# A mixture-of-experts block on one core: eight weight slots instead of six, chunk copies on ScalarE and GpSimd, bias rows of additional chunks by DMA

## The diff under test

There are eight slots, so each expert's first chunk has its own. The two new ones are the room that held the attention's split operands (`w2_room`, 2 x 16 KB in each partition, which now lies over slots 6 and 7); the loads into them start when the u products (slot 6) and the attention's output products (slot 7) are done. The weights of additional chunk m go to slot m, once the pair m // 2 has made its w2 product. ScalarE copies `xc` out of the sorted tokens, GpSimd copies `rows_c`; the first four start columns are loaded into their registers ahead. On GpSimd the copies of pair p + 1, where that is an additional pair, stand ahead of the store of pair p and behind the store of pair p - 1. The additional chunks' b1 and owner come from memory by a DMA of their own, beside that of b2. `count_more` is cut in two: the second half, `place_more`, which ends in `meta_ready`, runs on VectorE behind the bias additions of pair 1.

```diff
--- before.py
+++ after.py
@@ -51,7 +51,7 @@
 BIAS_LEN = 128
 EPS = 1e-5
 CHUNK = 64
-SLOTS = 6
+SLOTS = EXP
 MORE = 8
 PAIRS = EXP // 2
 MORE_PAIRS = MORE // 2
...
@@ -132,11 +131,12 @@
         bank = [ctx.enter_context(nc.psum_tensor(f"bank{i}", [P, 512], F32)) for i in range(8)]
 
 
+        slots_at = -(-nc.sbuf_base // 32) * 32
         slots = sb("slots", [P, SLOTS, WCOLS])
-        w_emb = slots[:, SLOTS - 2, 0:FK * H].rearrange("p (k n) -> p k n", k=FK)
-        w_uv = slots[:, SLOTS - 2, FK * H:FK * H + HK * UV].rearrange("p (k n) -> p k n", k=HK)
-        x_in = slots[:, SLOTS - 1, 0:FK * N].rearrange("p (k n) -> p k n", k=FK)
-        w_o = slots[:, SLOTS - 1, FK * N:FK * N + EK * H].rearrange("p (k n) -> p k n", k=EK)
+        w_emb = slots[:, 4, 0:FK * H].rearrange("p (k n) -> p k n", k=FK)
+        w_uv = slots[:, 4, FK * H:FK * H + HK * UV].rearrange("p (k n) -> p k n", k=HK)
+        x_in = slots[:, 5, 0:FK * N].rearrange("p (k n) -> p k n", k=FK)
+        w_o = slots[:, 5, FK * N:FK * N + EK * H].rearrange("p (k n) -> p k n", k=EK)
 
         def w1(slot):
             return slots[:, slot, 0:HK * DFF].rearrange("p (k n) -> p k n", k=HK)
@@ -145,13 +145,13 @@
             return slots[:, slot, HK * DFF:WCOLS].rearrange("p (k n) -> p k n", k=DK)
 
 
-        w2_room = sb("w2_room", [P, 2 * 2 * DK * H], F32R)
+        w2_room = nc.alloc_sbuf_tensor_at("w2_room", [P, 2 * WCOLS], F32R, offset=slots_at + 6 * WCOLS * 4)
         uv_at, xn_at = HK * UV, 2 * HK * UV
         uv_hi = w2_room[:, 0:uv_at].rearrange("p (k n) -> p k n", k=HK)
         uv_lo = w2_room[:, uv_at:xn_at].rearrange("p (k n) -> p k n", k=HK)
         xnT_hi = w2_room[:, xn_at:xn_at + HK * N].rearrange("p (k n) -> p k n", k=HK)
         xnT_lo = w2_room[:, xn_at + HK * N:xn_at + 2 * HK * N].rearrange("p (k n) -> p k n", k=HK)
-        u_parts = w2_room[:, 2 * DK * H:].rearrange("p (a m n) -> p a m n", a=2, m=EK)
+        u_parts = w2_room[:, WCOLS:].rearrange("p (a m n) -> p a m n", a=2, m=EK)
 
         hid_room = sb("hid_room", [P, 2 * TILES * H + 2 * EK * H], F32R)
         wo_parts = hid_room[:, 2 * TILES * H:].rearrange("p (a m n) -> p a m n", a=2, m=EK)
@@ -214,9 +214,8 @@
         xc = sb("xc", [P, 2, HK, 2 * CHUNK])
         rows_c = sb("rows_c", [P, 2, 2 * CHUNK])
         wt = sb("wt", [P, 2, 2])
-        owner_more = sb("owner_more", [P, MORE_PAIRS])
         token_u = sb("token_u", [P, PAIRS + MORE_PAIRS], U32)
-        b1_more = sb("b1_more", [P, MORE, DK])
+        b1_more = sb("b1_more", [P, MORE, DK + 1])
         LNS = 2 * TILES + PAIRS + MORE_PAIRS
         stats = sb("stats", [P, LNS, 6])
         mv = sb("mv", [P, LNS, 2])
...
@@ -424,42 +423,50 @@
             sp.dma_start(w_o, owT).then_inc(in_ow, 16)
             sp.wait_ge(in_gate, 16)
             sp.wait_ge(in_bias, 16)
-            for e in range(SLOTS - 2):
+            for e in range(4):
                 sp.dma_start(slots[:, e, :], expw[e]).then_inc(in_w[e], 16)
             sp.dma_start(table[:, :], table_d).then_inc(in_table, 16)
             sp.wait_ge(emb_done, TILES)
             sp.wait_ge(uv_hi_ready, 2)
             sp.wait_ge(uv_lo_d, 1 + HK)
             sp.wait_ge(uv_lo_p, 1)
-            sp.dma_start(slots[:, SLOTS - 2, :], expw[SLOTS - 2]).then_inc(in_w[SLOTS - 2], 16)
+            sp.dma_start(slots[:, 4, :], expw[4]).then_inc(in_w[4], 16)
             sp.wait_ge(score_done, TILES)
             for n in range(2):
                 sp.dma_start(b2[side(n), 0:PAIRS, :].rearrange("p e h -> p (e h)"), b2_d[n].partition_broadcast(CHUNK))\
                     .then_inc(in_b2, 16)
             sp.wait_ge(wo_lo, 1)
-            sp.dma_start(slots[:, SLOTS - 1, :], expw[SLOTS - 1]).then_inc(in_w[SLOTS - 1], 16)
-
-            def slot_free(n):
-
-                sp.wait_ge(yc_done, (n - SLOTS) // 2 + 1)
-
-            for e in range(SLOTS, EXP):
-                slot_free(e)
-                sp.dma_start(slots[:, e % SLOTS, :], expw[e]).then_inc(in_w[e % SLOTS], 16)
+            sp.dma_start(slots[:, 5, :], expw[5]).then_inc(in_w[5], 16)
+            sp.wait_ge(u_done, EK)
+            sp.dma_start(slots[:, 6, :], expw[6]).then_inc(in_w[6], 16)
+            sp.wait_ge(o_done, TILES)
+            sp.dma_start(slots[:, 7, :], expw[7]).then_inc(in_w[7], 16)
+
             sp.wait_ge(meta_ready, 1)
             more = sp.value_load(meta[0:1, M_MORE:M_MORE + 1], min_val=0, max_val=MORE)
-            for m in range(MORE):
-                with sp.If(more > m):
-                    e = sp.value_load(meta[0:1, M_EXPERT + m:M_EXPERT + m + 1], min_val=0, max_val=EXP - 1)
-                    slot_free(EXP + m)
-                    i = (EXP + m) % SLOTS
-                    sp.dma_start(slots[:, i, :], expw[bass.ds(e, 1)].rearrange("a p n -> (a p) n"))\
-                        .then_inc(in_w[i], 16)
-                    if m:
-                        sp.wait_ge(in_b2_more, 16 * m)
-                    sp.dma_start(b2[side(m), PAIRS + m // 2, :],
-                                 b2x_d[bass.ds(e, 1), :].rearrange("a h -> (a h)").partition_broadcast(CHUNK))\
-                        .then_inc(in_b2_more, 16)
+
+            def load_rows(m):
+
+                e = sp.value_load(meta[0:1, M_EXPERT + m:M_EXPERT + m + 1], min_val=0, max_val=EXP - 1)
+                sp.dma_start(b1_more[:, m, :], b1x_d[bass.ds(e, 1)].rearrange("a p n -> (a p) n")).then_inc(in_more[m], 16)
+                sp.dma_start(b2[side(m), PAIRS + m // 2, :],
+                             b2x_d[bass.ds(e, 1), :].rearrange("a h -> (a h)").partition_broadcast(CHUNK))\
+                    .then_inc(in_more[m], 16)
+                return e
+
+            def load_weights(m, e):
+
+                sp.wait_ge(yc_done, m // 2 + 1)
+                sp.dma_start(slots[:, m, :], expw[bass.ds(e, 1)].rearrange("a p n -> (a p) n")).then_inc(in_w[m], 16)
+
+            for q in range(MORE_PAIRS):
+                with sp.If(more > 2 * q):
+                    e = load_rows(2 * q)
+                    load_weights(2 * q, e)
+                    load_rows(2 * q + 1)
+                with sp.If(more > 2 * q + 1):
+                    e = sp.value_load(meta[0:1, M_EXPERT + 2 * q + 1:M_EXPERT + 2 * q + 2], min_val=0, max_val=EXP - 1)
+                    load_weights(2 * q + 1, e)
 
 
         @block.gpsimd
@@ -536,18 +543,38 @@
 
                 rsqrt(2 * TILES + p)
                 pool.wait_ge(result_ready, p + 1)
-                pool.wait_ge(token_ready, p + 1)
+                pool.wait_ge(token_ready, p + 1 if p < PAIRS else 2 * p + 2 - PAIRS)
                 pool.indirect_dma_start(out, bass.IndirectOffsetOnAxis(ap=token_u[:, p:p + 1], axis=0),
                                         result[:, p % RESULTS, :], None, bounds_check=N - 1, oob_is_err=False)\
                     .then_inc(out_stored[p % RESULTS], 16)
 
-            for p in range(PAIRS):
-                store(p)
+            def fetch_rows(n, start):
+
+                if n >= 4:
+                    pool.wait_ge(turned, n // 2 - 1)
+                pool.tensor_copy(rows_c[:, n // 2 % 2, side(n)], slot_rows[:, bass.ds(start, CHUNK)])\
+                    .then_inc(rows_c_ready, 1)
+
+            pool.wait_ge(offs_ready, 1)
+            starts = [pool.value_load(meta[0:1, n:n + 1], min_val=0, max_val=N) for n in range(4)]
+            pool.wait_ge(rows_ready, 1)
+            for n in range(4):
+                fetch_rows(n, starts[n])
+            for n in range(4, EXP):
+                fetch_rows(n, pool.value_load(meta[0:1, n:n + 1], min_val=0, max_val=N))
+            store(0)
             pool.wait_ge(meta_ready, 1)
             more = pool.value_load(meta[0:1, M_MORE:M_MORE + 1], min_val=0, max_val=MORE)
-            for q in range(MORE_PAIRS):
-                with pool.If(more > 2 * q):
-                    store(PAIRS + q)
+            for p in range(1, PAIRS + MORE_PAIRS):
+                if p + 1 - PAIRS >= 0 and p + 1 < PAIRS + MORE_PAIRS:
+                    with pool.If(more > 2 * (p + 1 - PAIRS)):
+                        for m in (2 * (p + 1 - PAIRS), 2 * (p + 1 - PAIRS) + 1):
+                            fetch_rows(EXP + m, pool.value_load(meta[0:1, M_FROM + m:M_FROM + m + 1], min_val=0, max_val=N))
+                if p < PAIRS:
+                    store(p)
+                else:
+                    with pool.If(more > 2 * (p - PAIRS)):
+                        store(p)
             for p in range(PAIRS):
                 pool.wait_ge(out_stored[p % RESULTS], 16)
             for q in range(MORE_PAIRS):
@@ -636,12 +663,21 @@
                 act.wait_ge(ntop_ready, 1)
                 act.activation(expl[:, t, :], logit[:, t, :], ACT.Exp, bias=ntop[:, t:t + 1],
                                accum_out=expsum[:, t:t + 1]).then_inc(exp_ready, 1)
+            act.wait_ge(offs_ready, 1)
+            starts = [act.value_load(meta[0:1, n:n + 1], min_val=0, max_val=N) for n in range(4)]
             act.wait_ge(sort_done, 1)
 
```

(122 more changed lines are left out.)

## The program it belongs to

```python
x = hidden_states.reshape(-1, h)                     # 512 x 256
gate_probs = softmax(x @ gate_w.T)
expert_idx = argmax(gate_probs, axis=-1)
expert_w = take_along_axis(gate_probs, expert_idx[:, None], axis=1)[:, 0]
for e in range(8):
    ye = relu(x @ w1[e] + b1[e]) @ w2[e] + b2[e]     # w1[e] 256 x 1024, w2[e] 1024 x 256
    out = out + where(expert_idx == e, ye * expert_w[:, None], 0)
h = layernorm(h + out)
...
```

## Baseline

| | before |
|---|---|
| median of 3 runs | 134.0 us (131.87 to 134.44) |
| profiled execution | 132.82 us |
| its span | 131.1 us |
| PE busy | 103.6 us (79%) |
| DVE busy | 71.6 us (55%) |
| ACT busy | 35.4 us (27%) |
| POOL busy | 35.2 us (27%) |
| expert weights, to landing | 12 x 2048 KB, median 13.6 us |

### Profiler output for the unedited kernel

One profiled execution on the slowest core, in us unless ns is written; L12 is line 12 of the kernel. 1 busy time (PEld: TensorE's weight loads), 2 busy tenths in 40 slices (PEclk: granted clock), 3 DMA queues, 4 the chain that ended last, 5 costly groups with the idle time before them and its releaser, 6 DMA issues.

```text
span 131.1 us, 3402 instructions
## 1 busy us (share of the span) xinstructions
PE 103.6 (79%) x1333; PEld 84.9 (65%) x1333; DVE 71.6 (55%) x225; ACT 35.4 (27%) x78; POOL 35.2 (27%) x49
## 2 busy tenths in 40 slices
PE   6898988797758989899699979927992992599800
PEld 2475856584647985579699679817882982597500
DVE  0012865589998688495377977555435424042430
ACT  0040555898334324731040040302202202020000
POOL 5000768409944943000000001304002204000341
PEclk9999999999999999999999999996899999779985
DMA  3998599999999993000000089999998997100000
GB/s 90 341 377 318 128 447 455 420 420 440 420 426 401 273 376 130 5 0 0 5 5 2 5 250 445 415 408 403 362 388 327 337 371 315 41 0 5 7 29 26
DMA packets 5672, 31.51 MB, mean 240 GB/s; under 512 B 1023, under 2 KB 2322, under 8 KB 4116
## 3 DMA queue, kind: packets, MB, share of 16 engines
q1 hardware_dynamic: 3508, 28.60, 56.2%
q10 hardware_dynamic: 1856, 2.11, 4.6%
q0 software_dynamic: 288, 0.53, 1.1%
HBM read 30.71 MB, written 0.79 MB: 240 GB/s over the span
## 4 chain that ended last, share of the span: by engine, by line
issue 53%; POOL 13%; DVE 11%; DMA 6%; ACT 6%; PE 4%; ACTq 3%; POOLq 1%; DVEq 0%
DMA slots<-uv_wT_d 6%; POOL rstd L481 4%; POOL out L540 4%; PE bank L698 4%; POOL w_room L529 3%; DVE att L1033 3%; ACTq L561 2%; DVE uT L952 2%; ACT uT L582 1%; POOL w_room L488 1%; ACT rotary L608 1%; ACT rotary L603 1%; DVE rotary L1022 1%; ACT w_room L576 1%; DVE att L1030 1%
## 5 line engine op out<-in xcount | busy, mean ns | idle before, releaser
L871 PE MATMUL bank<-xc,slots 128*64 128x64 f32 x768 | 27.4, 237 | 11.6 <-DMA slots<-expert_w_d 7.1
L871 PEld LDWEIGHTS bank<-xc,slots 128*64 128x64 f32 x768 | 26.6, 151 | 12.9 <-issue 9.0
L481 POOL TENSOR_TENSOR rstd<-vare,minus_half 128x1 f32<-128x1 f32 x14 | 8.5, 608 | 74.1 <-DVE vare L947 74.0
L902 PE MATMUL bank<-slots,v 128*64 128x256 f32 x192 | 21.8, 381 | 0.0
L651 ACT ACTIVATE v<-v 128x256 f32<-128x256 f32 x24 | 9.0, 417 | 46.6 <-DVE v L1177 46.6
L902 PEld LDWEIGHTS bank<-slots,v 128*64 128x64 f32 x192 | 15.3, 137 | 4.3
L698 PE MATMUL bank<-w_room 128*128 128x512 f32 x54 | 13.6, 399 | 1.1 <-DVE w_room L991 0.7
L666 PE MATMUL bank<-slots 128*128 128x256 f32 x48 | 11.6, 388 | 1.1 <-DMA slots<-embed_wT_d 0.6
L698 PEld LDWEIGHTS bank<-w_room 128*128 128x128 f32 x54 | 9.7, 188 | 3.7 <-issue 1.6
L666 PEld LDWEIGHTS bank<-slots 128*128 128x128 f32 x48 | 8.7, 190 | 4.1 <-DMA slots<-embed_wT_d 1.5
L540 POOL DMA_INDIRECT out<-uT,token_u x6 | 6.4, 1061 | 8.2 <-DVE uT L952 8.2
(11 more groups left out here) (132 smaller groups left out, 144.2 us busy)
## 6 DMA issues: line engine op xcount, KB each, us to landing
slots<-expert_w_d SPq DMA_DIRECT2D x12, 2048.0 KB, 13.6
slots<-patchesT_d SPq DMA_DIRECT2D x6, 256.0 KB, 6.3
slots<-embed_wT_d ACTq DMA_DIRECT2D x6, 128.0 KB, 4.4
slots<-uv_wT_d ACTq DMA_DIRECT2D x1, 640.0 KB, 8.2
slots<-uv_wT_d SPq DMA_DIRECT2D x1, 512.0 KB, 4.2
slots<-o_wT_d SPq DMA_DIRECT2D x1, 512.0 KB, 4.7
rotary<-expert_b_d SPq DMA_DIRECT2D x2, 256.0 KB, 11.5
rows<-param_rows_d ACTq DMA_DIRECT2D x1, 384.0 KB, 8.6
```

The source lines that it names most:

```text
L481: pool.tensor_tensor(rstd[:, i:i + 1], vare[:, i:i + 1], minus_half[:, :], ALU.pow)\
L871: mm = pe.matmul(hid_bank(n, c // 4)[at:at + P // 2, c % 4 * CHUNK:(c % 4 + 1) * CHUNK], w1(n % SLOTS)[:, k, c * P + at:c * P + at + P // ...
L902: mm = pe.matmul(yc_bank(p)[side(n), :], hid[:, p % 2, c, side(n)], w2((2 * p + n) % SLOTS)[:, c, :], start=(c == 0), stop=(c == DK - 1))
```

## Forecast, written ahead of the run

TensorE, busiest from 61 us but waiting mostly for expert weights, was taken to bound the kernel: 134.0 us less 14.6 us of waits and slow matmuls, plus 4.2 us of waiting for GpSimd, makes 123.6 us, between 120.0 and 127.5.

## Timing with the edit

The kernel now needs 7.1% less time.

| | before | after |
|---|---|---|
| median (4 runs each) | 132.94 us (131.19 to 134.44) | 123.28 us (121.93 to 124.99) |
| ratio | | 0.929, 95% interval 0.915 to 0.943 |
| profiled execution | 132.82 us | 122.46 us |
| its span | 131.1 us | 120.7 us |
| PE busy | 103.6 us (79%) | 99.9 us (83%) |

The account below looks back on a forecast made before the run.

Parts of the forecast that it names:

- the sum: Whole kernel: 134.0 us, less 14.6 us of removed waits and slow matmuls, plus 4.2 us given back, makes 123.6 us.
- What bounds the stage: Expert stage, from 61 us: TensorE is busiest but idles 11.6 us, mostly for expert weights flowing at 5.9 us a set.
- What the early loads remove: Hidden-layer matmuls: 11.6 us of waits and 3.0 us of slow blocks go, about 14.6 us in all.
- What comes back, and through whom: Two additional pairs: TensorE waits for GpSimd's late row copies, 4.2 us together; the last weights land within that wait.
- GpSimd's share: Each additional pair: TensorE waits some 2 us for rows GpSimd cuts behind a store, 4.2 us for both pairs.
- The store behind the w2 product: GpSimd, additional pairs: the store ahead of the row copies ends 4.4 us after the w2 product it belongs to.
- The register loads and copies behind it: GpSimd, behind that store: two register loads and two copies add some 1.7 us, estimated from VectorE's.
- The weights were put 1.6 us too early: Additional chunks: four sets, 23.6 us of flow from about 74 us, the last landing near 102 us.
- Moving the copies off VectorE: Chunk copies: leaving VectorE takes away the register load before each (0.52 us) and the late second chunk.
- The way to no gain: Expert stage: GpSimd's and ScalarE's copies and register loads take several microseconds a pair; 135 us; within 2% 0.04, slower 0.02.

## Afterwards

### Why the time came out as forecast, and which step was wrong

The main cause of the gain is that two of the eight regular weight sets (2 MB for each chunk of 64 tokens) no longer load in the expert stage, but ahead of it, where DMA was idle before: from 52 to 56 us it moved 4 GB/s before and 438 after. That change alone, put into the kernel before with all copies left on VectorE, took 122.56 us, 0.928 of before (0.920 to 0.936); the whole change measured 0.929 (0.915 to 0.943) and, again on another chip, 0.918 (0.908 to 0.928). With those two loads held back and everything else of the change kept, the kernel took 130.19 us, 0.984 of before (0.974 to 0.994). The time of 123.28 us lies 0.3 us beside the 123.6 us that were forecast, but that closeness is in part luck. Two terms of the sum erred in opposite directions, as told below. And the sum started from 134.0 us, where the median before is 132.94 us with a fourth execution: the gain was forecast as 10.4 us and measured 9.7.

**What bounds the stage: right.** The prediction said that TensorE is the busiest engine in the expert stage and yet waits for weights, which flow without a pause at 5.9 us for 2 MB. In the changed kernel the sets of the four additional chunks (8 to 11, in two pairs) are left in the stage; the last three of them landed at 92.5, 98.2 and 103.6 us, 5.7 and 5.4 us apart. TensorE's two waits of 2.10 and 2.90 us ended 0.5 us behind the first and the third of these. The Trainium skill, "DMA: Bandwidth & Descriptors", section "Where 436 GB/s comes from", puts the ceiling of the on-chip side at 435 GB/s and names about 358 GB/s as what binds a transfer from HBM. By an estimate from the page's figures a set would take 4.8 us at 435 GB/s and 5.9 us at 358. The sets' distances of 5.4 to 5.9 us lie nearer the second, but 358 GB/s is no ceiling in these traces: from 52 to 56 us the changed kernel moved 438 GB/s, and from 91 to 93 us 447.

**What the early loads remove: right.** The prediction reckoned with 11.6 us of waits and 3.0 us of slow matmuls as removable. The waits before the hidden layer's matmuls fell from 11.6 to 5.0 us, and their busy time from 27.4 to 24.0 us, so the slow part measured 3.4 us. TensorE was granted 1.2 GHz behind its waits of 3.30 and 3.82 us before (blocks of 3.59 and 3.49 us), and stayed at 2.4 GHz behind 2.10 and 2.90 us after (2.09 us). With the two loads held back, waits of 3.29 and 3.74 us and blocks of 3.40 and 3.58 us were back. So each of the four waits of 3.29 to 3.82 us cost its length and then 1.3 to 1.5 us more, and those of 2.10 and 2.90 us their length alone. The Trainium skill, "TensorE: Matmul & The Clock Gate", section "What's actually happening", says of the clock that "the default state is throttled, and activity releases the throttle"; the granted clock in these rows agrees.

**What comes back, and through whom: wrong.** This is the step that failed. The prediction had GpSimd give back 4.2 us, because it cuts the rows of an additional pair behind a store, and had the last weights land within that wait, near 102 us. In the trace it is the other way round. The last weights landed at 103.6 us, TensorE waited 2.10 and 2.90 us for those of chunks 9 and 11, the second chunks of the two additional pairs, and so came to the rows only at 95.4 and 106.4 us, when GpSimd's copies had been done since 93.9 and 104.2 us. Three runs show it. Without the additional chunks' weight loads the kernel took 119.47 us against 122.58, and only then did TensorE wait for GpSimd. With GpSimd's copies moved one store earlier on top, it took 116.8 us, and the matmuls of the two additional pairs came 2.0 us sooner together. With the earlier copies alone, and all loads kept, it took 122.35 us against 122.58: nothing.

**Both sizes in that step.** GpSimd's share was put at 2.1 us a pair and measures 1.0. (The prediction's own terms, 4.4 + 1.7 us to the end of the copies against 4.2 us until TensorE wants them, give 1.9 us a pair and 3.8 together, not the 4.2 that it added.) The store behind the w2 product was right: 4.4 us expected and 4.4 measured, from VectorE's first step behind the product at 89.11 us to the store's end at 93.49. The register loads and copies behind it were not: 1.7 us, estimated from VectorE's 0.52 us of idle time before each copy, against 0.42 us in all. That is the part of this term that was mis-sized. On GpSimd the two copies stand without a gap behind the store's 1.04 us, so that the register loads show no time of their own. The weights were put 1.6 us too early: the last landed 103.57 us in, while the count of additional chunks was ready at 73.6 us, as expected. The b1 and b2 rows of chunk 8 are issued ahead of the first weights, at 75.27 and 75.81 us, and the weights at 76.51 us. Chunk 9's set landed 16.0 us after that, for two sets, where before the first two sets took 14.1 us (75.14 to 89.2 us). Why they were slower isn't settled, but five kernels line up. With the second set issued 0.4 us behind the first, the two took 14.1 us (before, and with the two loads held back); at 1.9 and 3.1 us behind it, 14.8 and 14.9 us (with the early loads alone, and with the earlier copies alone); at 3.7 and 4.0 us, in two traces of the changed kernel, 15.8 and 16.0 us. No run tests whether that is the cause. 4.2 us too much from GpSimd and 5.0 us of weight waits that had been counted as hidden in it nearly cancel.

**Moving the copies off VectorE: a real relief that buys nothing here.** The prediction counted the two waits for VectorE (1.08 and 1.05 us before 77 us) among what goes. They did go, but with the early loads alone they stayed (1.09 and 1.06 us) and the span was 120.6 us against 120.7: TensorE then waited 0.78 us for the last weights instead of 2.90, and began the last chunk at 103.97 instead of 104.07 us. A gain ahead of a fixed landing time turned into a longer wait for it. Where the landing itself hangs on a product that waited for VectorE, the relief reaches the end: with the two loads held back, the first load went out at 73.60 us instead of 75.14, and the kernel was 1.7 us faster than before. That these 1.5 us are the cause of the 1.7 is argued from the trace, not shown by a run of its own.

**The way to no gain: didn't come.** The strongest rival in the prediction was that copies and register loads on ScalarE and GpSimd cost several microseconds a pair. A copy took 0.31 us on ScalarE with 0.39 us between two, and GpSimd's two 0.42 us.

### What to carry to other kernels

Where a stage is held up by the last of a row of equal transfers, count how many of them are left in it and from when they can flow; moving some into a stretch with idle DMA brings the last landing forward. Here that was worth less than their flow time: two sets of 5.9 us were moved, and the last landing came 8.8 us sooner (103.6 for 112.4 us), because the sets that are left could start only at 76.51 us and the first two of them flowed more slowly. The clock that long waits cost comes on top (3.4 us here). Relief for an engine ahead of such a landing only lengthens the wait for it, unless that engine releases the transfers. When two waits overlap, forecast which ends last from both, and test it by taking each away: here the one hidden behind the other was worth 2.0 us only once the first was gone.

### What the runs showed of the hardware beyond that

- The idle time in front of a chunk copy with its register load differs by engine. It was 0.50 to 0.55 us on VectorE before the copies of chunks 1 to 3 (in the kernel before), 0.27 to 0.39 us on ScalarE and 0.26 and 0.45 us on GpSimd (in the kernel after), and nothing on GpSimd when a 1.04 us indirect DMA stood ahead.
- In two runs TensorE stopped within a group of four matmuls whose inputs were there (after the first of them), for 1.16 us in the run with the early loads alone and for 1.09 us with the earlier copies alone. The profile puts it down to "issue". In both runs weights were flowing and it was the turn of the first additional pair. Neither run without those loads shows it, and neither do the two traces of the changed kernel, where weights flowed as well. Its cause is open.
